# Plain fp32 products for the first pair's first layer, in a four-layer graph network on eight cores

## The diff under test

For pair 0, the first layer works on unsplit fp32 operands: z is x less its mean, rstd is applied where ScalarE reads the products, and the degree's reciprocal and the sum with the self part move to a VectorE step (combine), followed by relu. The weight for sage_y is used as loaded and is split after that, for pair 1 on. The degree of pair 0 comes from TensorE (node_deg) on the transposed adj; adj of pair 0 itself is loaded last. x's second half is loaded from ScalarE's queue. The warm-up works on zeros and is 8 matmuls long; the sequences are written anew.

```diff
-WARM_UP = 20
-FILL = {("turn_first", 1): 9, ("node_deg", 1): 2, ("sage_y", 0): 2, ("sage0", 0): 0}
+WARM_UP = 8
+FILL = {("sage_y", 0): 4, ("self1", 0): 2, ("sage0", 0): 0}
-DEGREE_BY_TENSOR = (1,)
+DEGREE_BY_TENSOR = (0, 1)
 TENSOR = """
-    turn_first/0.4 turn_first/1.5 node_deg/1.0 sage_y/0.5 self1/0.3 turn0/1.6 self0/0.7 sage0/0 sage1/0 self0/1.5
-    turn0/2.1 sage_y/1.6 self1/1.7 sage_y/2.0 sage1/1 sage0/1 turn0/3.2 self0/2.1 self1/2.6 turn1/0.3 sage_y/3.4
+    turn_first/0.4 turn_first/1.3 sage_y/0.5 node_deg/0.0 node_deg/1.6 self1/0.7 turn0/1.0 sage0/0.3 self0/0.2
+    sage1/0.4 sage_y/1.2 self1/1.3 turn0/2.4 self0/1.6 sage0/1 sage1/1 sage_y/2.7 turn0/3.5 self0/2.1 self1/2.3
...
 SCALAR = """
-    split_first/0 turn_first/0 split_first/1 turn_first/1 split/1 adj_hi/0 adj_hi/1 sage_y/0 turn0/1 adj_hi/2 scale0/2
+    turn_first/0 split/0 turn_first/1 sage_y/0 split/1 adj_hi/0 adj_hi/1 self1/0 turn0/1 self0/0 sage0/0 sage1/0
...
 VECTOR = """
-    first_stats/0 degree/0 first_moments/0 first_var/0 degree_inv/0 first_factor/0 first_scale/0 first_stats/1
-    first_moments/1 first_var/1 split_first/0 turn_first/0 split_first/1 first_factor/1 first_scale/1 first_stats/2
+    first_stats/0 first_moments/0 first_stats/1 first_scale/0 first_moments/1 first_var/0 first_scale/1 split/0
+    first_var/1 first_stats/2 first_stats/3 first_moments/2 first_moments/3 first_var/2 first_var/3 degree_inv/0
...
 (the rest of the four sequences, and that of GpSimd, are ordered anew as well)
+        first_hT, first_y = sage_relu[1][:].rearrange("p g (c n) -> p g c n", c=fc), z[1][1]
 @block.sync
-            for g in range(2):
-                sp.dma_start(xs[0][:, g, :], rows_of(f"x0{g}")).then_inc(x_first_landed[g], DMA_INC)
+            sp.dma_start(xs[0][:, 0, :], rows_of("x00")).then_inc(x_first_landed[0], DMA_INC)
+            load_weight(0)
             sp.dma_start(adj_t_sb[0].rearrange("p g m -> p (g m)"), rows_of("adjT0")
...
 @block.gpsimd
-            nc.gpsimd.memset(minus_half[:], -0.5).then_inc(const_made, 1)
+            nc.gpsimd.memset(prob[0][:], 0.0).then_inc(const_made, 1)
             nc.gpsimd.memset(ident[:], 0.0).then_inc(const_made, 1)
...
+            nc.gpsimd.memset(minus_half[:], -0.5).then_inc(const_made, 1)
+            nc.gpsimd.memset(prob[1][:], 0.0).then_inc(const_made, 1)
 @block.scalar
-            act.dma_start(adj_sb[0].rearrange("p g m -> p (g m)"), rows_of("adj0")
-                          ).then_inc(adj_first_landed, DMA_INC)
-            act.dma_start(stage[0], rows_of("w0")).then_inc(w_landed[0], DMA_INC)
+            act.dma_start(xs[0][:, 1, :], rows_of("x01")).then_inc(x_first_landed[1], DMA_INC)
-            def first_weight_hi(c):
-                act.wait_ge(w_landed[0], DMA_INC)
-                nc.scalar.activation(w_agg[0][:, c, :], w_stage[0][:, c, :], ACT.Copy).then_inc(w_first_hi, 1)
             def turn_first(g):
                 act.wait_ge(mm["turn_first"], g + 1)
-                nc.scalar.activation(hT[0][0][0][:, g], view("turn_first", g, fc, P),
-                                     ACT.Relu).then_inc(hi["turn_first"], 1)
+                nc.scalar.activation(first_hT[:, g], view("turn_first", g, fc, P),
+                                     ACT.Relu).then_inc(read["turn_first"], 1)
+            def sage_y_first():
+                act.wait_ge(mm["sage_y"], 1)
+                act.wait_ge(got["first_rstd"], 2)
+                v = view("sage_y", 0, 2, feat)
+                for g in range(2):
+                    last = nc.scalar.activation(first_y[:, g, :], v[:, g, :], ACT.Copy, scale=rstd[0][0][:, g:g + 1])
+                last.then_inc(read["sage_y"], 1)
+            def self_first(step, g):
+                def do(_):
+                    act.wait_ge(self_mm[g], 1)
+                    act.wait_ge(got["first_rstd"], 2)
+                    nc.scalar.activation(sage_relu[0][:, g, :], view(step, 0, feat), ACT.Copy,
+                                         scale=rstd[0][0][:, g:g + 1]).then_inc(self_read[g], 1)
 @block.vector
-            def first_weight_lo(c):
-                dve.wait_ge(w_first_hi, c + 1)
-                nc.vector.tensor_tensor(w_agg[1][:, c, :], w_stage[0][:, c, :], w_agg[0][:, c, :].bitcast(F32),
-                                        ALU.subtract).then_inc(w_first_lo, 1)
+            def combine(g):
+                dve.wait_ge(mm[f"sage{g}"], 1)
+                dve.wait_ge(self_read[g], 1)
+                dve.wait_ge(got["deg_inv"], 1)
+                nc.vector.scalar_tensor_tensor(sage_relu[0][:, g, :], view(f"sage{g}", 0, feat), deg_inv[0][:, g:g + 1],
+                                               sage_relu[0][:, g, :], ALU.mult, ALU.add).then_inc(got["combined"], 1)
             def scale_first(n):
                 j, g = divmod(n, 2)
-                dve.wait_ge(got["first_rstd_deg"], n + 1)
+                if j == 0:
+                    dve.wait_ge(got["first_moments"], n + 1)
+                    nc.vector.tensor_scalar(z[0][0][:, g, :], xs[0][:, g, :], mean_var[0][0][:, g, 0:1], None,
+                                            ALU.subtract).then_inc(got["first_z"], 1)
+                    return
-            def turn_first(g):
-                h, l = hT[0][0]
...
 @block.tensor
             def aggregate_first():
                 free_bank("sage_y", 0)
+                pe.wait_ge(w_landed[0], DMA_INC)
                 v = view("sage_y", 0, 2, feat)
                 for g in range(2):
                     pe.wait_ge(read["turn_first"], g + 1)
                     for c in range(fc):
-                        pe.wait_ge(w_first_lo, c + 1)
-                        last = product(v[:, g, :], pick(hT[0][0], g, c), pick(w_agg, c), start=c == 0, stop=c == fc - 1)
+                        last = nc.tensor.matmul(v[:, g, :], first_hT[:, g, c, :], w_stage[0][:, c, :],
+                                                start=c == 0, stop=c == fc - 1)
+            def self_first(step, g):
+                free_bank(step, 0)
+                pe.wait_ge(w_landed[1], DMA_INC)
+                pe.wait_ge(read["turn_first"], g + 1)
+                v = view(step, 0, feat)
+                for c in range(fc):
+                    last = nc.tensor.matmul(v, first_hT[:, g, c, :], w_stage[1][:, c, :], start=c == 0, stop=c == fc - 1)
+                last.then_inc(self_mm[g], 1)
+            def spread_first(step, g):
+                free_bank(step, 0)
+                pe.wait_ge(adj_t_first_landed, DMA_INC)
+                pe.wait_ge(read["sage_y"], 1)
+                nc.tensor.matmul(view(step, 0, feat), adj_t_sb[0][:, g, :], first_y[:, g, :],
+                                 start=True, stop=True).then_inc(mm[step], 1)
-            pe.wait_ge(const_made, 3)
+            pe.wait_ge(const_made, 1)
             for _ in range(WARM_UP):
-                nc.tensor.transpose(bank_of(*tensor_order[0])[:, 0:P], ident[:], ident[:])
+                nc.tensor.matmul(bank_of(*tensor_order[0])[:, 0:P], prob[0][:], prob[0][:], start=True, stop=True)
+            pe.wait_ge(const_made, 4)
 blocks(core), the order of the packed input
-        yield "adj0", ap[first]
         yield "w0", by_block(w0_t[feat:])
```

More of the change, by code:

```diff
@@ L41 @@
[L41 to L50, removed]
@@ new lines @@
+    turn1/0.0 sage_y/3.2 self0/3.5 qkv0/0.4 sage0/2 sage1/2 qkv1/0.7 turn0/4.0 self1/3.6 turn1/1.4 sage1/3 sage0/3
+    sage_y/4.3 qkv1/1.1 turn0/5.0 adj_k/0.5 qkv0/1.6 self0/4.1 sage0/4 turn1/2.3 adj_k/1.2 logit_row/0.5 sage_y/5.0
+    self1/4.6 sage1/4 logit_row/1.2 prob_col/0.7 self0/5.4 turn0/6.3 qkv1/2.7 qkv0/2.6 sage_y/6.5 sage0/5 self1/5.1
+    turn1/3.7 prob_col/1.3 sage1/5 turn0/7.0 self0/6.4 adj_k/2.5 sage0/6 qkv1/3.3 near1/0.2 logit_row/2.3 self1/6.7
+    sage1/6 qkv0/3.6 sage_y/7.1 hid1/0.4 turn1/4.5 adj_k/3.0 prob_col/2.7 near1/1.2 att_w/0.3 near2/0.0 logit_row/3.7
@@ new lines @@
+    qkv1/4.6 qkv0/4.4 hid2/0.6 self0/7.3 sage0/7 hid1/1.2 prob_col/3.4 adj_k/4.5 near1/2.0 turn1/5.1 self1/7.4
+    supp3/0.6 sage1/7 qkv0/5.7 logit_row/4.0 turn1/6.2 qkv1/5.1 near2/1.3 gcn0/0.0 prob_col/4.6 gcn1/0.4 adj_k/5.5
+    hid1/2.7 hid2/1.0 qkv1/6.5 logit_row/5.2 near1/3.7 qkv0/6.6 prob_col/5.1 near2/2.4 turn1/7.2 supp3/1.6 adj_k/6.0
+    hid1/3.1 hid2/2.3 gcn0/1.7 near1/4.6 logit_row/6.1 gcn1/1.5 qkv0/7.4 near2/3.2 supp3/2.0 turn3/0.6 hid2/3.2
+    qkv1/7.4 hid1/4.3 diff_y1/0.7 prob_col/6.5 diff_y0/0.1 adj_k/7.4 near2/4.6 near1/5.5 gcn0/2.0 turn3/1.7 gcn1/2.3
@@ new lines @@
+    att_rows/0.2 hid2/4.6 supp3/3.3 diff_y0/1.1 near1/6.0 logit_row/7.7 hid1/5.5 gcn1/3.4 trans/0.2 diff_y1/1.1
+    supp3/4.3 near2/5.4 gcn0/3.7 prob_col/7.5 hid1/6.6 hop_z/0.1 att_rows/1.2 turn3/2.5 diff_z/0 hop_b/0.0 hid2/5.6
+    near2/6.3 gcn0/4.7 trans/1.2 diffuse1/0 gcn1/4.1 diff_y0/2.7 diff_y1/2.4 hop_a/0.1 diffuse0/0 att_rows/2.0
+    hid2/6.5 near1/7.3 supp3/5.1 hop_z/1.6 turn3/3.2 hid1/7.3 diff_z/1 hop_a/1.2 gcn0/5.1 diff_y1/3.7 hop_b/1.0
```

(85 more changed lines are left out.)

94 lines of the change are left out of this document (31 added, 63 removed).

## What the kernel has to compute

```python
h = jnp.maximum(_layernorm(x, axis=-1), 0.0)       # (x - mean) * rstd, then relu
deg = jnp.sum(adj, axis=-1, keepdims=True)
agg = jnp.einsum('bij,bjf->bif', adj, h) / jnp.maximum(deg, EPS)
x = x + relu(jnp.einsum('bnf,of->bno', jnp.concatenate([h, agg], axis=2), W))
# layer 1: attention scores q k' summed over adj, softmax over nodes, weights on v
# layer 2: three graph convolutions; layer 3: two hops of diffusion with a learned transition
```

## The kernel as it stood

| | before |
|---|---|
| time, median of 3 runs | 183.56 us (182.41 to 183.85) |
| profiled execution | 183.48 us |
| its span, slowest core (all cores) | 181.5 us (180.1 to 181.5) |
| TensorE busy | 174.6 us, 96% |
| VectorE busy | 141.3 us, 78% |
| ScalarE, GpSimd busy | 118.9 us, 89.5 us |

### One profiled run, no edit

One profiled execution on the slowest core, in us unless ns is written; L12 is line 12 of the kernel. 1 busy time (PEld: TensorE's weight loads), 2 busy tenths in 40 slices (PEclk: granted clock), 3 DMA queues, 4 the chain that ended last, 5 costly groups with the idle time before them and its releaser, 6 DMA issues.

```text
span 181.5 us, 4277 instructions; the slowest of 8 cores (180.1 to 181.5 us)
## 1 busy us (share of the span) xinstructions
PE 174.6 (96%) x1407; PEld 173.1 (95%) x1407; DVE 141.3 (78%) x479; ACT 118.9 (65%) x282; POOL 89.5 (49%) x162
## 2 busy tenths in 40 slices
PE   6699999999999999999999999999999999999993
PEld 6599998999999999999999999999999999999992
DVE  2597998998989797999995977885656964875563
ACT  3238788668776749578859577696865476478610
POOL 2255878837647448616353207281073208963052
PEclk9969999999999999999999999999999999999999
DMA  6899991000000000000000000000001101003013
GB/s 156 243 290 327 359 240 69 2 4 0 4 2 0 0 4 0 2 4 0 0 2 4 0 4 0 0 4 0 2 4 59 58 4 60 0 4 116 0 58 116
DMA packets 5636, 9.96 MB, mean 55 GB/s; under 512 B 752, under 2 KB 2416, under 8 KB 5616
## 3 DMA queue, kind: packets, MB, share of 16 engines
q1 hardware_dynamic: 5328, 9.31, 16.3%
q10 hardware_dynamic: 288, 0.39, 0.7%
HBM read 7.61 MB, written 2.10 MB: 53 GB/s over the span
## 4 chain that ended last, share of the span: by engine, by line
PE 85%; POOL 4%; DMA 3%; DVE 3%; ACT 1%; issue 1%; ACTq 0%; POOLq 0%; DVEq 0%
PE bank L965 22%; PE bank L966 22%; PE bank L967 22%; PE bank L1129 8%; PE bank L983 5%; DMA qkv_s<-in_packed_dram 3%; PE bank L1141 2%; POOL given L432 1%; POOL rstd L397 1%; PE bank L1185 1%; PE bank L1163 1%; ACT z_s L533 1%; PE bank L945 1%; PE bank L1148 0%; PE bank L1154 0%
## 5 line engine op out<-in xcount | busy, mean ns | idle before, releaser
L391 POOL TENSOR_SCALAR var_eps<-mean_var 128x2 f32<-128x2 f32 x30 | 7.0, 234 | 52.5 <-DVE mean_var L697 51.8
L965 PE MATMUL bank<-w_hop_lo,hT_hi_s 128*128 128x256 f32 (+1 forms) x96 | 27.8, 290 | 0.0
L966 PE MATMUL bank<-w_hop_hi,hT_lo_s 128*128 128x256 f32 (+1 forms) x96 | 27.0, 281 | 0.0
L967 PE MATMUL bank<-w_hop_hi,hT_hi_s 128*128 128x256 f32 (+1 forms) x96 | 27.0, 281 | 0.0
L397 POOL TENSOR_TENSOR rstd<-var_eps,minus_half 128x2 f32<-128x2 f32 x30 | 22.9, 764 | 0.7
L689 DVE BATCH_NORM_STATS2 stats<-given 128x6 f32<-128x256 f32 x60 | 22.1, 410 | 0.5 <-POOL given L432 0.3
L533 ACT ACTIVATE z_s<-given,shift,rstd 128x256 f32<-128x256 f32 x32 | 17.5, 601 | 3.1 <-POOL shift L411 3.1
L965 PEld LDWEIGHTS bank<-w_hop_lo,hT_hi_s 128*128 128x128 f32 x96 | 18.1, 189 | 0.1
L966 PEld LDWEIGHTS bank<-w_hop_hi,hT_lo_s 128*128 128x128 f32 x96 | 18.2, 190 | 0.0
L967 PEld LDWEIGHTS bank<-w_hop_hi,hT_hi_s 128*128 128x128 f32 x96 | 18.1, 188 | 0.0
L454 POOL TENSOR_TENSOR given<-floored_s,given 128x512 f32<-128x512 f32 x7 | 9.0, 1289 | 17.9 <-DVE floored_s L902 17.9
(11 more groups left out here) (169 smaller groups left out, 667.1 us busy)
## 6 DMA issues: line engine op xcount, KB each, us to landing
given<-in_packed_dram SPq DMA_DIRECT2D x4, 512.0 KB, 10.2
out_dram<-given SPq DMA_DIRECT2D x7, 256.0 KB, 2.0
z_s<-in_packed_dram SPq DMA_DIRECT2D x4, 256.0 KB, 10.9
given<-in_packed_dram SPq DMA_DIRECT2D x7, 128.0 KB, 6.3
given<-in_packed_dram SPq DMA_DIRECT2D x2, 384.0 KB, 7.8
hid_s<-in_packed_dram SPq DMA_DIRECT2D x2, 256.0 KB, 12.0
floored_s<-in_packed_dram SPq DMA_DIRECT2D x2, 256.0 KB, 10.7
qkv_s<-in_packed_dram SPq DMA_DIRECT2D x1, 384.0 KB, 8.5
```

The lines of the kernel that those rows point to most:

```text
L965: nc.tensor.matmul(out_ap, lh, rl, start=start, stop=False, skip_group_check=True)
L966: nc.tensor.matmul(out_ap, ll, rh, start=False, stop=False, skip_group_check=True)
L967: return nc.tensor.matmul(out_ap, lh, rh, start=False, stop=stop, skip_group_check=True)
```

## A guess before measuring

TensorE was taken to bound the kernel nearly everywhere after its start. Pair 1's first product at 11.3 instead of 17.34 us, less about 1 us of later steps and a 1 us bubble, left about 4 us: 179.4 us, range 177.0 to 182.0.

## Timing with the edit

About level: a run takes 0.49% less time than it did.

The changed kernel takes 182.26 us (median of 20 runs), the kernel before 182.72 us in the same job (20 runs). The ratio is 0.9951, with a 95% interval from 0.9932 to 0.997: faster by half a per cent, not by the 2.3% that was forecast, and outside the range of 177.0 to 182.0 us.

The account below looks back on a forecast made before the run.

Parts of the forecast that it names:

- My sum: Over pairs 0 to 2 at the start: pair 1's earlier first product, less later steps and a bubble, leaves about 4 us.
- two steps that now come later: TensorE steps of about 1 us that ran ahead of pair 1's first product and now come later.
- Pair 1's first product at 11.3 us: TensorE, first layer: starts at 11.3 instead of 17.34 us, after x lands and some 4.5 us of preparation.
- The starting point: Kernel before: second transposes released at 9.27 us, first product 10.99, pair 1's 17.34; clock 0.50 up to 12 us.
- Early start: Pair 0 on TensorE: second transposes near 5.3 us, first product near 6 us, if the weight lands by then.
- The price of a plain fp32 product: Pair 0 on TensorE: 0.22 us per 256 columns; 10 plain products take 2.2 us against 3.5 for 30 split, saving 1.3.
- Pair 2 leaves another bubble of 1 us: At pair 2, after pair 1's earlier start, a further 1 us of the lead is lost, so about 4 us remain.
- VectorE loses more work than it gains: VectorE, 28.10 of 30 us busy, sheds pair 0's halves, more work than the change adds.
- The way to a slower kernel: TensorE's small waits from 10 to 60 us plus a longer 1.2 GHz clock eat the 4 us: 185 us; slower has 0.06.
- The pause that would keep the clock at 1.2 GHz: Part of the slower case: a TensorE pause keeps its clock at 1.2 GHz longer, helping eat the 4 us gain.

## Looking back

### Why the prediction was wrong

The kernel is 0.5% faster (0.9951, interval 0.9932 to 0.997) and not 2.3%. The main cause of the measured outcome: pair 0's first product starts 3.9 us earlier (6.06 instead of 9.99 us, medians of the eight cores), but pair 1 is only 2.2 us ahead at like work and pair 3 only 1.0 us, and that 1.0 us reaches the end (middle core 180.40 to 179.59 us, means over the runs). The lead went half to work of TensorE that moved or grew behind the first product, half to waits for pairs 1 and 2, which ScalarE and VectorE didn't make ready sooner (on core 4 about 1.6 and 1.4 us of 3.0 us).

My sum, which gave a gain of 4 us, was: pair 1's first product 6.0 us earlier (11.3 instead of 17.34 us), less 1 us for two steps that now come later, less a bubble of 1 us at pair 2. It measured 3.2 us, less 1.1, less 1.2. So the term that failed is pair 1's first product, by 2.8 us: 1.65 us because it started at 12.95 us, and 1.2 us because 17.34 us wasn't the kernel's.

- **Pair 1's first product at 11.3 us, set by a chain of 4.5 us behind its x: wrong, 12.95 us. This is the step that failed.** On core 4 it started at 12.89 us, 1.6 us late. Its x was there at about 7.2 us instead of 6.8, the chain from x to the low half of its transposes took 5.2 us and ended at 12.39 us, and then the product waited 0.5 us for a PSUM bank. The order of TensorE puts three plain products of pair 0 behind pair 1's transposes, and ScalarE must read the last of them, self0, before that bank is free. On all eight cores the product started 0.05 to 0.06 us behind this read, 0.3 to 0.5 us after the low half was ready. I had no such wait in the sum. Without it little would have come: with half of pair 0's plain products left out, the bank was free at 12.47 us and the low half ready at 12.45 us on core 4, and the product started 0.3 us earlier. Loading pair 1's x earlier didn't help: the weight of sage_y landed later for it and the middle core rose by 0.4 us.
- **The starting point: wrong.** I read 9.27, 10.99 and 17.34 us, and a clock of 0.50 from 10 to 12 us, on the profiled slowest core and took them for the kernel. The seven others had the full clock there, the first product at 9.80 to 10.72 us and pair 1's at 15.75 to 16.67 us. Against the medians of the eight cores, 9.99 and 16.17 us, 1.0 and 1.2 us of the expected lead were that core's own. One of the four operations that I took for the splitting of the weight (0.19 us) was the low half of pair 0's transposes.
- **Early start: right.** I expected the second transposes near 5.3 us and the first product near 6 us; on core 4 both halves' transposes ended at 5.71 us, and the median of the first product is 6.06 us. With split products put back for pair 0 it was 7.08 us. So 1.0 us of the 3.9 us is the split that a plain product doesn't need; the other 2.9 us come from the loads, the scaling by the mean alone and the order together, which no run takes apart.
- **The price of a plain fp32 product: wrong.** I put 0.22 us for 256 columns, from "16 in 1.79 us" for 128 columns, and so 1.3 us saved. The 16 are records, and a plain fp32 product leaves two: those were 8 products of 0.22 us. At 256 columns one takes 0.43 to 0.45 us beside 0.35 us for the three split matmuls that it replaces. Ten take about 4.4 us on core 4, and the 30 split ones, which I had put at 3.5 us, took 3.9 us on core 4 of the kernel before: 0.5 us more, where I had 1.3 us less. The Trainium skill, in "FP8 and Floating Point Precision", section TensorE Precision Notes, says that true FP32 makes four passes through the array. By that rule, the trace agrees: 0.44 us beside 0.117 us for one fp32r matmul of that width is 3.8 times as long.
- **What that error was worth.** The 1.3 us stood in pair 0's end, not in the sum of 4 us. With 4 of the 10 plain products left out, 1.8 us of TensorE's work, the middle core fell by 0.87 us, to 178.72; the rest became waits. At that rate, as an estimate, about 0.9 us more would have come had the products cost what I thought, not the whole difference of 1.9 us.
- **Pair 2 leaves another bubble of 1 us: right in size** (2.2 us of lead fell to 1.0 us), and it isn't the placing of one step. With the self weight's low half moved ahead, TensorE's wait of 0.4 us went away at one step and came back at the next, and pair 3 started at the same time. The new evictions of pair 0 on ScalarE are a part of it: cut to one column they gave 0.31 us on the middle core.
- **VectorE loses more work than it gains: right** (141.3 to 139.9 us) and of little use, as the steps added on ScalarE stand in the chain that counts between 12 and 18 us.
- **The way to a slower kernel, small waits from 10 to 60 us with VectorE so full: half right.** Such waits are there up to 20 us, on core 4 some 1.4 us more of them than before, and took a good part of the lead. Behind 20 us none adds up. The pause that would keep the clock at 1.2 GHz didn't come.

The products themselves are not what spoils the change. With split products in their place, their halves made by VectorE in an order fitted to them, and all else as changed, the kernel took 1.014 (1.0083 to 1.0198) of the time before: TensorE waited 0.87 and 1.11 us for low halves on a core at full clock, pair 1 came 2.1 us later, and on the other cores the pause was followed by 0.50 of the clock. A plain product is dearer work and much shorter latency, and at this start latency pays.

Still open: how the 2.9 us split exactly between the plain products, the degrees (0.8 us of TensorE's time, of which pair 1's half ran ahead of the first product before) and the waits, since relief at one came back in part at the next in each experiment. No run puts self0 in another bank, or the old warm-up, loads or order back alone.

### What to carry to other kernels

When a chain at the start of a pipeline is cut, compute the lead again at each later hand-over (second tile, third tile), at equal work done: what arrives there is what the end gets. In that sum a tile waits for its own chain and also for the read that frees its PSUM bank. Before pricing an instruction from a count in the trace, divide by what the code issues, since one plain fp32 matmul is two records. And read starting points on several cores: the slowest one carries its own accident.
